# A constant full-array product in every step of a gated recurrence, ahead of TensorE's wait

## Chip, cores and metric

The kernel runs on the 8 cores of one Trainium2 chip. The 8 cores do not talk to each other. The metric is the device time of the slowest core, in microseconds. The engines of a core are TensorE (PE: matmul; PEld: its weight load), VectorE (DVE), ScalarE (ACT), GpSimd (POOL) and SyncE (SP, which issues the DMAs).

## What is computed

The input is `x`, 2 sequences of 2048 tokens with 128 channels. A layer norm with modulation by a condition vector leads into a recurrent attention; its output, gated, is added to `x`; a second modulated layer norm leads into six layers of windowed attention (16 heads of 64, window 32) with feed-forward parts. The change is in the recurrence, whose reference is, per token and head (8 heads, key and value size 64):

```
mem   = 0.9 * mem + dt;  spike = (mem > 0.5);  mem = mem - 0.5 * spike
alpha = sigmoid(at + asp * spike)
beta  = sigmoid(bt + sum(spike * bsp)) ;   (alpha = 1, beta = 0 where no spike is active)
s     = s * alpha[..., None]
pred  = einsum('bhk,bhkv->bhv', kt, s)
s     = s + (beta * kt)[..., None] * (vt - pred)[:, :, None, :]
out   = einsum('bhk,bhkv->bhv', qt, s)
```

`q`, `k`, `v`, the drive `dt` and the gates are products of the convolved, normed input with weight matrices. All data are fp32.

## The kernel before

Each core runs the whole 2048-token stream up to its own 512 tokens (zeros where the stream has not begun) and keeps the last 768 tokens (`REGION`) for the windowed layers. Stages, each behind a barrier: modulation, norm and convolution (to about 100 us of the span), the recurrence (its state steps run from 173 to 766 us), then the gate, the feed-forward of the recurrent block and the six windowed layers.

In the recurrence the stream is cut into 16 groups of 128 tokens (`GROUP`, `NG`). A group has 16 chunks of 8 tokens, taken in pairs: 8 state steps per group, 128 in all. For a chunk pair the sequential rule is turned into matrices ahead of time (`matrices`: small 32x32 and 64x32 tiles of TensorE, four positions of the array one behind the other, `SPREAD`), and the state `S` (128 partitions: two halves of 64 keys; 4 x 64 values) is carried from step to step:

- POOL decays the state: `sd = S * p16` (line 547 is its helper `times`).
- TensorE computes `U` in bank `UQ`: 8 tile products from `vbr` (line 768) and 16 from `S` (line 780); for the last six groups also 16 for the query rows (line 774). It raises `u_mm`.
- DVE masks `U` into `ux`, head by head (line 1469), and raises `ux_ready`.
- TensorE waits for `ux_ready` and computes the update in banks `DS` and `DS1`: 8 products, lhs 32 rows of `kdx`, rhs 128 columns of `ux` (line 789), each with `start=True`. It raises `ds_mm`.
- DVE adds: `S' = sd + ps[DS:DS+2]` (line 1475) and raises `s_ready`, on which the next step's POOL and TensorE work waits. TensorE has passed that wait before it comes to the next step's update, so banks `DS` and `DS1` have been read by then.

Every engine runs one queue in program order, and the order is written out by hand: one period of the loop `for p in range(FIRST_PERIOD, LAST_PERIOD)` holds, for each engine, calls such as `run(state, p - 1, 6)`, between pieces of work on other groups: the matrices of the next group, the projections of the group after it (`fronts`), spikes and gates (`elements`), outputs (`output`, last six groups only). For TensorE, `state(g, 4t)` is the `U` part of step t and `state(g, 4t + 2)` its update; what stands between the two differs with t. Between them are: step 0, two pieces of `matrices` (and an output piece); step 1, one piece of `matrices` (line 736) and three of `elements` (lines 752 and 746), while the long pieces of lines 961 and 965 stand between the update of step 0 and `U` of step 1; step 2, one projection and output pieces; step 3, half a drive projection (line 746) and an output piece; step 4, the query projection and an output piece, both in the last groups only; step 5, a projection, tile products and column sums; step 6, tile products; step 7, tile products, lines 887 and 954 and more, across the period's boundary. DVE's order has the scan of the spikes (lines 1447 and 1460, 512 steps each) between the two state operations. DVE's spike work runs three groups ahead of the state, and so it ends before the last groups' state steps.

Constants used by the change: `s.ident` (128x128 identity) and `s.ones_block` (128x128, ones in the two 64x64 diagonal blocks), both in SBUF since the first stage.

Of the kernel before, what the change touches and what calls it, by code (L numbers as in the profile page):

```python
# [17 lines left out]
DK = 64  # L18
# [368 lines left out]
def recurrence(nc, s):  # L387
# [7 lines left out]
    a, ps = s.a, s.ps  # L395
# [10 lines left out]
    with ExitStack() as c:  # L406
# [68 lines left out]
        UQ, DS, DS1, KB, LINKS, CHAIN, MAT0, MAT1 = range(8)  # L475
# [37 lines left out]
        with nc.Block() as block:  # L513
# [210 lines left out]
            def _(pe):  # L724
# [29 lines left out]
                def state(g, u):  # L754
                    t = u // 4
                    n, par = NP * g + t, g % 2
                    opair = NP * outs(g) + t
                    if u % 4 == 0:
                        if t == 0:
                            pe.wait_ge(q["vrow_in"], 4 * g + 4)  # L760
                            pe.wait_ge(q["wx_ready"], 2 * g + 2)
                        pe.wait_ge(q["s_ready"], n + 1)
                        if gives(g):
                            pe.wait_ge(q["uq_in"], opair)
                            if t == 0:
                                pe.wait_ge(q["qx_ready"], 2 * outs(g) + 2)
                        for k in SPREAD:
                            pe.matmul(U[QUAD[k]], tt[QUAD[k], par, t, :], vbr[QUAD[k], par, t, :], start=True, stop=False,
                                      skip_group_check=True, tile_position=(32 * k, 32 * k))
                        if gives(g):  # L770
                            for j in range(2):
                                for k in SPREAD:
                                    m = 2 * (k % 2) + j
                                    pe.matmul(QS[QUAD[k]], qx[HALF[k // 2], outs(g) % 2, j, t, k % 2, :], S[HALF[k // 2], n % 2, m, :],
                                              start=False, stop=(j == 1), skip_group_check=True,
                                              tile_position=(64 * (k // 2), 32 * k))
                        for j in range(2):
                            for k in SPREAD:
                                m = 2 * (k % 2) + j
                                ins = pe.matmul(U[QUAD[k]], wx[HALF[k // 2], par, j, k % 2, t, :], S[HALF[k // 2], n % 2, m, :],  # L780
                                                start=False, stop=(j == 1), skip_group_check=True,
                                                tile_position=(64 * (k // 2), 32 * k))
                        ins.then_inc(q["u_mm"], 1)
                    elif u % 4 == 2:
                        if t == 0:
                            pe.wait_ge(q["drow_in"], 4 * g + 4)
                        pe.wait_ge(q["ux_ready"], n + 1)
                        for k in SPREAD:
                            ins = pe.matmul(ps[HALF[k // 2], DS + k % 2, 0:2 * DK], kdx[QUAD[k], par, t, :],  # L789
                                            ux[QUAD[k]].rearrange("p m v -> p (m v)"), start=True, stop=True,  # L790
                                            tile_position=(32 * k, 64 * (k // 2)))
                        ins.then_inc(q["ds_mm"], 1)
# [249 lines left out]
                for p in range(FIRST_PERIOD, LAST_PERIOD):  # L1042
                    run(matrices, p - 1, 23)
                    run(elements, p + 1, 2)
                    run(state, p - 2, 30)
                    run(output, p - 2, 0)
                    run(matrices, p, 0)
                    run(state, p - 1, 0)
                    run(output, p - 2, 1)
                    run(matrices, p, 1)  # L1050
                    run(matrices, p, 2)
                    run(state, p - 1, 2)
                    run(matrices, p, 3)
                    run(elements, p + 1, 4)
# [1512 lines left out]
```

## Time and profile before

| | us |
|---|---|
| median of 3 runs | 1505.33 (1502.02 to 1506.59) |
| profiled execution, own time | 1506.13 |
| its span, slowest core (core 6) | 1504.3 |
| spans of the 8 cores | 1492.3 to 1504.3 |
| first and last state update on core 6 | 175.3 and 765.9 |
| mean granted TensorE clock, by core | 0.856 to 0.868 |

The profile is of one execution. An engine's busy time is the union of its instructions; matmuls are pipelined, so that TensorE can be "busy" while its array has room. The granted clock is 1.00 at 2.4 GHz and 0.50 at 1.2 GHz; a value in between is a mean over stretches at the two levels. In a list of waits, "A <- B" says that A's engine sat idle before A until B ended; "issue" is idle time with nothing in the profile to explain it.

### The profile page before, as it was taken

To read this page: it belongs to the slowest core of one execution; us is meant where nothing else is said; L and a number is where in the kernel's file an instruction comes from. 1 tells how busy PE (TensorE), PEld (TensorE's weight loads), DVE (VectorE), ACT (ScalarE), POOL (GpSimd) and SP (SyncE) were. 2 spreads that over 40 slices of the span, in tenths; PEclk is the share of its full clock that TensorE was granted. 3 is DMA by queue.
4 is the path that set the end of the run, shared out by engine and by line. 5 is a ranking of instruction groups with operands and counts; after the bars stand their busy time and mean duration, and the time that the engine had idled before them with its cause. 6 is when DMAs were issued, how large, how long until landed. Compare 5 with 4: busy or idle time off the path is not lost. (4 is left out here: it accounts for less than half of the span.)

```text
span 1504.3 us, 54277 instructions; the slowest of 8 cores (1492.3 to 1504.3 us)
## 1 busy us (share of the span) xinstructions
PE 1193.0 (79%) x22822; PEld 880.8 (59%) x22822; DVE 1170.8 (78%) x3011; ACT 868.2 (58%) x1817; POOL 716.9 (48%) x687
## 2 busy tenths in 40 slices
PE   4045788888888898988875788888888888898875
PEld 2024666666666677766642466666566566665663
DVE  4668898999889898874225899998799888898871
ACT  4135665555556566664323467777677666776662
POOL 0225676666667776667212444443443444344420
PEclk9556787887878888988767899999999999999995
DMA  2300000000000000000023011131131131211010
GB/s 55 63 0 2 3 4 4 3 4 3 4 3 4 3 4 4 5 4 4 4 78 104 11 29 30 30 104 29 29 103 30 29 104 29 82 50 29 18 41 8
DMA packets 23364, 43.18 MB, mean 29 GB/s; under 512 B 4849, under 2 KB 15537, under 8 KB 22354
## 3 DMA queue, kind: packets, MB, share of 16 engines
q1 hardware_dynamic: 23122, 39.71, 9.0%
q8 instruction: 181, 2.97, 0.8%
q14 instruction: 61, 0.50, 0.1%
HBM read 22.27 MB, written 0.26 MB: 15 GB/s over the span
## 5 line engine op out<-in xcount | busy, mean ns | idle before, releaser
L2063 PE MATMUL ps<-layer_wqkv,xs 128*128 128x512 f32 x392 | 191.7, 617 | 20.9 <-DVE k_parts L2347 6.7
L1460 DVE TENSOR_TENSOR_SCAN ps<-small_consts,ps 128x64 f32<-128x64 f32 x512 | 149.9, 293 | 22.9 <-DVE rc_resets L1414 0.9
L547 POOL TENSOR_TENSOR rc_state_decayed<-rc_state,rc_p 128x256 f32<-128x256 f32 x128 | 92.5, 723 | 88.8 <-DVE rc_state L1475 87.6
L2047 POOL TENSOR_TENSOR pr<-pr,rs 128x1024 f32<-128x1024 f32 x32 | 60.8, 1902 | 133.8 <-DVE rs L2417 133.8
L2063 PEld LDWEIGHTS ps<-layer_wqkv,xs 128*128 128x128 f32 x392 | 70.5, 196 | 87.9 <-issue 86.5
L1447 DVE TENSOR_TENSOR ps<-rc_thresholds,ps 128x60 f32<-128x60 f32 x512 | 112.8, 220 | 10.5
L2258 ACT ACTIVATE pt<-ps 64x512 f32<-64x512 f32 x128 | 75.5, 590 | 58.0 <-PE ps L2126 55.7
L2037 POOL TENSOR_TENSOR qr<-qr,q_parts 128x1024 f32<-128x1024 f32 x32 | 76.6, 2394 | 52.3 <-DVE q_parts L2347 52.3
L2041 POOL TENSOR_TENSOR kr<-kr,k_parts 128x1024 f32<-128x1024 f32 x33 | 77.7, 2355 | 47.9 <-DVE k_parts L2347 47.4
L2114 PE MATMUL ps<-kt,qt 128*64 128x64 f32 x2048 | 69.7, 228 | 29.4 <-DVE qt L2409 15.1
L2210 ACT ACTIVATE squares<-ps 128x1024 f32<-128x1024 f32 x65 | 66.5, 1023 | 41.5 <-PE ps L2063 40.4
L789 PE MATMUL ps<-rc_ux,rc_kd_rows 32*64 32x128 f32 x1024 | 67.2, 332 | 28.4 <-DVE rc_ux L1469 25.8
L2114 PEld LDWEIGHTS ps<-kt,qt 128*64 128x64 f32 x2048 | 66.1, 143 | 38.2 <-issue 38.2
L2020 POOL COPY xs<-xa 64x160 f32<-64x160 f32 x33 | 18.9, 574 | 137.1 <-PE ps L2063 78.2
L2386 DVE TENSOR_REDUCE rn<-squares 128x16 f32<-128x1024 f32 x65 | 78.6, 1209 | 0.0
L1475 DVE TENSOR_TENSOR rc_state<-rc_state_decayed,ps 128x256 f32<-128x256 f32 x128 | 53.0, 414 | 31.0 <-PE ps L789 28.5
L2149 PE MATMUL ps<-ot,layer_wo_pairs 128*128 128x128 f32 x512 | 66.3, 284 | 12.8 <-ACT ot L2267 12.8
L2139 PEld LDWEIGHTS ps<-pt,vs 128*64 128x64 f32 x2048 | 63.9, 141 | 18.6 <-issue 16.2
L2149 PEld LDWEIGHTS ps<-ot,layer_wo_pairs 128*128 128x128 f32 x512 | 62.0, 196 | 16.1 <-ACT ot L2267 15.2
L2139 PE MATMUL ps<-pt,vs 128*64 128x64 f32 x2048 | 68.3, 226 | 1.7 <-ACT pt L2258 1.7
L746 PE MATMUL ps<-conv_out,rc_w 128*128 128x128 f32 x304 | 56.7, 332 | 13.1 <-ACT rc_k_raw L1225 12.8
L1469 DVE TENSOR_TENSOR rc_ux<-ps,small_consts 128x128 f32<-128x128 f32 x128 | 36.4, 284 | 38.0 <-PE ps L780 37.6
(321 smaller groups left out, 3496.1 us busy)
## 6 DMA issues: line engine op xcount, KB each, us to landing
vs<-vs SPq DMA_DIRECT2D x33, 384.0 KB, 3.5
layer_wqkv<-in_wqkv SPq DMA_DIRECT2D x6, 1536.0 KB, 8.2
vs<-vs SPq DMA_DIRECT2D x32, 128.0 KB, 3.4
layer_wo_pairs<-in_wo SPq DMA_DIRECT2D x6, 512.0 KB, 8.2
layer_w<-in_w SPq DMA_DIRECT2D x6, 341.0 KB, 7.3
layer_w<-in_w SPq DMA_DIRECT2D x6, 192.0 KB, 6.7
x_stream<-in_x SPq DMA_DIRECT2D x4, 256.0 KB, 5.8
gate_wff<-in_L_attn_Wff SPq DMA_DIRECT2D x3, 256.0 KB, 4.5
```

Source lines behind the costliest of these rows:

```text
L547: return pool.tensor_tensor(out, x, y, ALU.mult)
L789: ins = pe.matmul(ps[HALF[k // 2], DS + k % 2, 0:2 * DK], kdx[QUAD[k], par, t, :], ux[QUAD[k]].rearrange("p m v -> p (m v)"), start=True, ...
L1447: dve.tensor_tensor(at_link(k)[:, :, :, 1:], of_block, at_link(k)[:, :, :, 0:1].broadcast_to([P, 2, 2, NTH]), ALU.is_gt).then_inc(q["above ...
L1460: dve.tensor_tensor_scan(links[:, to:to + SCAN], s.ratios, links[:, link(k):link(k) + SCAN], 0.0, ALU.mult, ALU.add).then_inc(q["resets"], 1)
L2037: pool.tensor_tensor(qr[:], qr[:], t2[:], ALU.add).then_inc(q["q_added"], 1)
L2041: pool.tensor_tensor(kr[:], kr[:], t3[:], ALU.add).then_inc(q["k_added"], 1)
L2063: ins = pe.matmul(ps[:, bank0 + m, :], xs[:, j % 2, HALO:HALO + TILE], wqkv[:, l % 2, col + 512 * m:col + 512 * m + 512], start=True, stop ...
L2114: ins = pe.matmul(ps[HALF[k], S0 + f, 64 * m:64 * m + 64], qt[:, m, n, :], kt[:, m, WIN * n:WIN * n + 2 * WIN], start=True, stop=True)
L2139: ins = pe.matmul(ps[HALF[e], O0 + k, 64 * m:64 * m + 64], vs[:, j % 2, 1 - k, DH * (2 * m + e):DH * (2 * m + e) + DH], pt[:, m, 2 * k + e ...
L2149: ins = pe.matmul(ps[:, O0, 0:TILE], wo[:, PLACE[j][0] % 2, m, :], ot[:, m, :], start=(m == 0), stop=(m == PAIRS - 1))
L2258: act.activation(pt[HALF[f], 4 * h:4 * h + 4, :, f, :].rearrange("p m n i -> p (m n) i"), ps[HALF[f], O0 + h, :].rearrange("p (n i) -> p n ...
L2386: dve.tensor_reduce(dst, heads(sq[:, k, :]), AX_X, ALU.add).then_inc(q["ssq"], 1)
```

## The change

Per state step, TensorE gets one more product, as the first instruction of the update part, ahead of the waits for `drow_in` (step 0 only) and `ux_ready`. The operands are the two constants, the product covers all 128 rows and 128 columns of the array and 128 columns of data, and it is written to the first 128 columns of bank `DS` on all partitions. Four of the eight update products of the step (those with k = 0, 2) then write the same cells with `start=True`, so that the result is not used. No wait, semaphore or other instruction is added, removed or moved.

```
                     elif u % 4 == 2:
+                        pe.matmul(ps[:, DS, 0:2 * DK], s.ident, s.ones_block, start=True, stop=True)
                         if t == 0:
                             pe.wait_ge(q["drow_in"], 4 * g + 4)
                         pe.wait_ge(q["ux_ready"], n + 1)
                         for k in SPREAD:
                             ins = pe.matmul(ps[HALF[k // 2], DS + k % 2, 0:2 * DK], kdx[QUAD[k], par, t, :],
                                             ux[QUAD[k]].rearrange("p m v -> p (m v)"), start=True, stop=True,
                                             tile_position=(32 * k, 64 * (k // 2)))
                         ins.then_inc(q["ds_mm"], 1)
```

## Rows read from the trace of the kernel before

**Rows 1.** The page, 40 slices: DVE's busy tenths, TensorE's granted clock.

```profile
DVE  4668898999889898874225899998799888898871
...
PEclk9556787887878888988767899999999999999995
```

**Rows 2.** Stretches of core 6: busy us by engine, granted clock.

```profile
core 6: us, PE busy (x) PEld busy (x) DVE busy (x) ACT busy (x) POOL busy (x), PEclk, DMA share, GB/s
173.00:432.00 259.00, 221.64 (x6370) 171.21 (x6362) 233.94 (x943) 142.21 (x373) 172.17 (x175) 0.80 0.01 4
432.00:546.00 114.00, 99.98 (x2985) 77.88 (x2983) 102.37 (x404) 71.91 (x180) 81.12 (x82) 0.84 0.02 4
546.00:700.00 154.00, 139.23 (x4538) 111.09 (x4536) 120.87 (x435) 95.72 (x254) 105.54 (x108) 0.89 0.02 4
700.00:766.00 66.00, 53.99 (x1814) 39.98 (x1806) 19.16 (x51) 17.02 (x51) 20.34 (x28) 0.78 0.02 4
```

**Rows 3.** Waits of DVE from 173 to 546 us: us, times, longest.

```profile
DVE rc_au L1529 <- PE ps L954: 3.4, 6, 1.2
DVE rc_state L1475 <- PE ps L789: 3.1, 6, 0.9
DVE rc_ux L1469 <- PE ps L780: 2.3, 6, 0.8
```

**Rows 4.** Waits of DVE from 546 to 766 us.

```profile
DVE rc_ux L1469 <- PE ps L780: 35.3, 29, 3.0
DVE rc_state L1475 <- PE ps L789: 25.3, 23, 3.0
```

**Rows 5.** Waits of the weight load, 173 to 546, then 546 to 766.

```profile
PEld ps L789 <- DVE rc_ux L1469: 27.1, 29, 2.4
...
PEld ps L789 <- DVE rc_ux L1469: 6.4, 10, 1.5
```

**Rows 6.** TensorE's timeline: start us, us, what, idle before.

```profile
332.57 0.71 PE L746 MATMUL ps<-leaky_conv,rc_w 128*128 128x128 f32 x4
333.21 0.45 PE L789 MATMUL ps<-rc_ux,rc_kd_rows 32*64 32x128 f32 x8
...
335.84 0.41 PE L780 MATMUL ps<-rc_state,rc_w_by_head 64*32 64x64 f32 x11 [1.02 <-issue]
337.05 0.45 PE L789 MATMUL ps<-rc_ux,rc_kd_rows 32*64 32x128 f32 x8 [0.79 <-DVE rc_ux L1469]
...
357.48 2.07 PE L961 MATMUL ps<-rc_spk,rc_bsp_blocks 128*128 128x128 f32 x8
359.34 1.92 PE L965 MATMUL ps<-conv_out,rc_wbeta_rep 128*128 128x128 f32 x8
```

**Rows 7.** Weight loads in the recurrence: busy us, mean ns, idle before.

```profile
L961 PEld LDWEIGHTS ps<-rc_spk,rc_bsp_blocks 128*128 128x128 f32 x112 | 23.6, 311 | 0.6
```

**Rows 8.** Stretches around a low clock, columns as in rows 2.

```profile
346.00:348.00 2.00, 1.95 (x148) 1.49 (x136) 1.83 (x8) 1.58 (x4) 2.00 (x3) 0.96 0.00 0
348.00:350.00 2.00, 1.47 (x45) 1.10 (x46) 1.89 (x10) 0.00 (x0) 2.00 (x3) 0.50 0.04 8
362.00:364.00 2.00, 2.00 (x20) 1.78 (x20) 1.86 (x10) 1.78 (x7) 1.99 (x2) 1.00 0.00 0
```

**Rows 9.** Cores 0, 5, 7 in turn, columns as in rows 2.

```profile
173.00:766.00 593.00, 510.04 (x15635) 395.21 (x15634) 470.79 (x1813) 326.50 (x856) 375.93 (x390) 0.84 0.02 4
...
173.00:766.00 593.00, 521.20 (x15544) 405.46 (x15546) 471.56 (x1810) 327.29 (x854) 375.95 (x390) 0.81 0.02 4
...
173.00:766.00 593.00, 514.68 (x15660) 398.12 (x15658) 469.78 (x1818) 329.65 (x860) 375.79 (x391) 0.83 0.02 4
```

**Rows 10.** State updates on cores 0, 5, 7: ns, first, last start.

```profile
L1475 DVE TENSOR_TENSOR rc_state<-rc_state_decayed,ps x128: 405/414/423, 171.6 to 763.0; 128x256 f32<-128x256 f32 x128
...
L1475 DVE TENSOR_TENSOR rc_state<-rc_state_decayed,ps x128: 406/414/423, 171.7 to 768.1; 128x256 f32<-128x256 f32 x128
...
L1475 DVE TENSOR_TENSOR rc_state<-rc_state_decayed,ps x128: 404/414/423, 172.1 to 754.5; 128x256 f32<-128x256 f32 x128
```

More of the change, by code:

```diff
@@ L784, in state @@
                     elif u % 4 == 2:
+                        pe.matmul(ps[:, DS, 0:2 * DK], s.ident, s.ones_block, start=True, stop=True)
                         if t == 0:
```

## The prediction

> **What bounds the kernel now.** I read the slices of the page first, then the stretches, then who waits for whom, then TensorE's timeline around a wait. The page [rows 1] shows what this change can touch: the recurrence's state steps lie in slices 5 to 21, where DVE mostly stands at 8 and 9 tenths, and the granted clock of TensorE at 6 to 9 tenths; from slice 24 on the clock is at 9 nearly throughout. All 128 additions lie there, and a barrier ends it, so that the rest moves as a block.
>
> The recurrence has three parts [rows 2]. From 173 to 546 us (ten groups) DVE is busy 336.3 of 373 us (233.94 + 102.37), and of its idle time only 3.4 + 3.1 + 2.3 = 8.8 us are waits of some length for TensorE at the three places shown [rows 3]. So DVE sets the pace there, and TensorE, busy 321.6 us, waits for it. From 546 to 700 us DVE has 120.9 us of work in 154 and PE 139.2: TensorE's queue is the nearer bound. From 700 to 766 us DVE's spike work is over (19.2 us busy in 66), and the chain TensorE, DVE, TensorE, DVE alone is left. In these two stretches DVE waits 35.3 + 25.3 us for the two products of the state step [rows 4].
>
> The new product stands ahead of a wait, but TensorE doesn't always wait there. The weight load of the masked rows' products sat idle for DVE 29 times in the 80 steps up to 546 us (27.1 us), and 10 times in the 48 steps after it (6.4 us) [rows 5]. In 89 of 128 steps other work keeps TensorE busy until the rows are ready.
>
> **What one product costs.** It is a 128x128 by 128x128 fp32 product, and the recurrence has many of these. At the full clock four of line 746 move the start of line 789 by 0.64 us (332.57 to 333.21), 0.16 us each; at the half clock the eight of line 961 take 1.86 us up to line 965 (357.48 to 359.34), 0.23 us each [rows 6]. At the mean clock here (0.78 to 0.89) I take 0.18 us. The whole addition is 128 x 0.18 = 23 us of TensorE's time, between 20.5 and 29.4 us by the two prices.
>
> A queue of such products is pipelined, and a single one between tile products might be less so. In rows, line 746 is followed by tile products within the 0.16 us counted, and the loads of line 961 last 311 ns each [rows 7] at a spacing of 0.23 us, so a load lies beside the product ahead of it. The Trainium skill (TensorE: Matmul & The Clock Gate, Part 3, The mechanism) says that a weight load overlaps with matmuls in flight only when their row groups differ, which the full array never allows; by that rule each product would cost its load too. That spacing, shorter than one load, speaks against it. By the rule the price would be about 0.31 + 0.23 = 0.54 us and the 38 exposed steps of the later part alone would add 20 us.
>
> **What of it reaches the end.** Where TensorE waits for the rows, the product lies in the wait. In the timeline line 780 starts its last 11 products at 335.84 us and line 789 comes at 337.05 after 0.79 us of idle time [rows 6]; 0.16 to 0.23 us fit. That covers 39 of 128 steps. If that cover were gone they would add 39 x 0.18 = 7 us.
>
> From 546 us on, 48 - 10 = 38 products go straight on a queue that sets the end: 38 x 0.18 = 6.8 us. Not all of it arrives, as DVE or POOL is late at a few steps; I take 6.
>
> Up to 546 us, 80 - 29 = 51 products make TensorE later by 9.2 us in all, but each wait for DVE lets it catch up. DVE sees it only in its waits for PE, 6 + 6 + 6 at three places [rows 3]. They lie mostly around the turn of a period, where the late steps follow each other, so that 18 x 0.18 = 3.2 us is a fair size. I take 3.5, between 0 and 9.2. The cost together is 9.5 us, and its bounds are 0 (all of it absorbed) and 29.4 us (all on the path at the half clock).
>
> **What it may give back: the clock.** TensorE is at the half clock in stretches. From 348 to 350 us it is at 0.50 after a stretch, 346 to 348 us, at 0.96, in which it ran 148 products, nearly all small tiles, and was busy 1.95 of 2 us; from 362 us it is at 1.00 after the 16 full-array products of lines 961 and 965, which fill TensorE's queue from 357.48 us on [rows 6, 8]. The engine ran small tiles before the fall and products over the full array before the rise, and the added product is of the second kind. The Trainium skill (TensorE: Matmul & The Clock Gate, Part 1) says the default state is throttled and activity releases it; by that rule the sum would have a gain in it as rival 1 does, and the trace agrees for the rise at 362 us.
>
> How much? The best comparison is inside the kernel: from 432 us on, each group also has the query projection (4 such products) and its column sums (2 of double width), which is as much full-array work per group as the 8 new products, with tile products beside it. The clock is 0.80 before and 0.84 after [rows 2]. I take +0.04 for the whole recurrence.
>
> What 0.04 is worth comes from the cores, which run the same program at clocks of their own luck. Core 0 at 0.84 against core 5 at 0.81 is 510.04 against 521.20 us of PE's busy time [rows 9], and 763.0 - 171.6 = 591.4 against 768.1 - 171.7 = 596.4 us from first to last state update [rows 10]: 5.0 us for 0.03. Core 7 at 0.83 needed 754.5 - 172.1 = 582.4, 14.0 us less than core 5 for 0.02. So 0.04 is worth 6.7 us by the one and 28 us by the other. The second holds other luck too, and part of the relation runs the other way (a stall makes a stretch thin and the clock fall), so I take 9 us, near the lower. Bounds: 0 and 28.
>
> **The sum.** 9.5 - 9 = +0.5 us on the profiled execution's own 1506.13 us, 1506.6 us; that execution is 0.8 us above the median of the runs, so 1505.8, say 1506 us. PE's load of 23 us is nearly what the clock takes out of PE's busy time (11.16 us for 0.03, so 15 us for 0.04). My own range for this case is 1501 to 1511. A measurement of this kernel can tell about 0.3% (4.5 us) from no change, which is nearly that range.
>
> **The rivals.**
>
> 1. The clock wins. For it: the clock is 0.89 from 546 to 700 us where the full-array work is thickest, so +0.04 need not be the end; and every fall that is avoided speeds up the products behind it. At +0.07 (the 0.90 of the best stretch, not the 0.83 of the whole) and 9 us per 0.04 it gives 16 us; with less cost in those steps (0.16 for 0.18 us, 8.5) the sum is -7.5: 1498 us. It decides once the mean of the recurrence passes about 0.88. Against it: up to 546 us DVE's waits for PE are 8.8 us in all on core 6 [rows 3], so that a faster PE can win little there.
>
> 2. The late steps pay in full and the clock stays. Mechanism: in steps 0, 1, 5, 6 and 7 other work fills the gap, and the product stands ahead of the eight products that DVE's state update waits for. From 546 us all 48 cost 0.23 us, 11 us, and before that DVE's waits pass on 3.5 us as above: 14.5 us, 1520 us. It decides once the clock's mean rises by less than 0.01. Against it: the stage with more full-array work has the higher clock [rows 2].
>
> 3. Nothing arrives: all products are hidden by waits and the clock doesn't change. That is the time of before, 1505 us, inside my own range. It is unlikely to be the reason, as 38 exposed products stand on the late chain.
>
> The rule on weight loads above would end at 1506 + 20 - 6 = 1520 us or more, beside rival 2.
>
> **Chances.** The forecast 0.36; rival 3, which a measurement can't tell from it, 0.06; rival 1, 0.30; rival 2, 0.22; the unhidden load 0.06. So faster by over 0.3% 0.30, within it 0.41, slower by over it 0.29 (a little of the forecast's case falls beyond the bound). The range reaches to both rivals: 1495 to 1519 us.
>
> **What the changed profile would show.** 128 more PE instructions and loads, at 0.16 to 0.23 us of spacing. Cost right: DVE's waits at lines 1469 and 1475 from 546 us on (60.6 us before) grow by some 6 us if the clock is set aside, and up to 546 us DVE's busy share stays near 0.90. Clock right: granted clock between 173 and 766 us about 0.87 for 0.83, with fewer stretches at 0.50. It is wrong to the fast side if that mean is 0.90 or more and the state updates of the cores take 580 us or less from first to last; wrong to the slow side if the clock doesn't move and the last 220 us get longer by more than 8 us. A new row of idle time before line 789 that no DVE instruction ends would point to the load.

## The result and the profile after

The change makes the kernel slower by 0.8% (a small effect, but its interval leaves out 1): 1517.18 us (median of 8 runs, 1514.31 to 1558.25) against 1504.07 us (median of 8, 1500.27 to 1511.73), ratio 1.0081 with a 95% interval of 1.0053 to 1.0109. The ratios here leave disturbed runs out, so they differ a little from the quotients of medians. The clock rose as forecast, and the time got longer all the same.

The page of the changed kernel, its row of busy times, the slices of DVE and of the granted clock (columns as before), and the row of the queue that brings instructions (packets, MB, share):

```profile
PE 1227.2 (81%) x23078; PEld 913.0 (60%) x23078; DVE 1171.3 (77%) x3011; ACT 869.7 (57%) x1817; POOL 715.9 (47%) x687
...
DVE  4578988888889888873234799998799888898871
...
PEclk8557787777889989988877799999999999999995
...
q8 instruction: 183, 3.00, 0.8%
```

PE was at x22822 before: 256 more matmuls and 256 more loads, not 128. An fp32 product is two loads and two matmuls in the records here. DVE's work is unchanged.

Core 6 of the changed kernel in the stretches of [rows 2], the last one up to its own last state update, and then from 173 to 766 us:

```profile
173.00:432.00 259.00, 233.20 (x6425) 182.96 (x6424) 230.61 (x931) 142.26 (x371) 171.66 (x175) 0.83 0.01 4
432.00:546.00 114.00, 100.10 (x2971) 79.31 (x2970) 102.92 (x404) 72.17 (x180) 80.58 (x82) 0.90 0.02 4
546.00:700.00 154.00, 138.62 (x4280) 112.12 (x4279) 117.42 (x419) 92.79 (x243) 102.59 (x105) 0.92 0.02 4
700.00:772.00 72.00, 64.85 (x2178) 49.73 (x2177) 22.65 (x61) 20.59 (x62) 22.99 (x31) 0.83 0.02 4
...
173.00:766.00 593.00, 532.00 (x15716) 421.03 (x15716) 471.84 (x1806) 326.97 (x852) 376.59 (x389) 0.87 0.02 4
```

Against [rows 2] the clock is higher by 0.03 to 0.06 in every stretch, and yet up to 432 us PE is busy 11.6 us longer (233.20 for 221.64) and DVE gets less done (230.61 for 233.94).

The new product itself on core 6 (ns least, median, most; first and last start), and the last state updates of the changed kernel on cores 0 and 2, the longest and the shortest:

```profile
L785 PEld LDWEIGHTS ps<-small_consts x256: 186/190/338, 169.7 to 771.0; 128*128 128x128 f32 x128
L785 PE MATMUL ps<-small_consts x256: 272/275/582, 169.7 to 771.1; 128*128 128x128 f32 x128
...
L1476 DVE TENSOR_TENSOR rc_state<-rc_state_decayed,ps x128: 403/420/423, 170.5 to 778.6; 128x256 f32<-128x256 f32 x128
...
L1476 DVE TENSOR_TENSOR rc_state<-rc_state_decayed,ps x128: 402/417/423, 171.1 to 768.0; 128x256 f32<-128x256 f32 x128
```

From first to last state update that is 608.1 and 596.9 us, where the three cores of [rows 10] had 591.4, 596.4 and 582.4. The waits of DVE for the two products of the state step from 546 us on (A waited for B: us, times, longest), core 6, to hold against [rows 4]:

```profile
DVE rc_state L1476 <- PE ps L790: 37.9, 32, 3.4
DVE rc_ux L1470 <- PE ps L780: 34.8, 33, 4.4
```

The wait for the update's products, 25.3 us before, is 37.9 us. The wait for `U` is as it was.

To see where the loss lies, I took from the traces of all eight cores how long each group (0 to 15) took: from the start of its first state update to the start of the next group's first, for group 15 to that of its own last. The table has the mean of the cores, and its difference to the kernel before; the sum runs to the end of the last update. "Clock" is the mean granted clock and "PE" the difference of PE's busy time, both between the first and the last state update. Each row is one execution; the sum of a row is good to some 3 us by my estimate, as the cores of one kernel alone spread over 14 us. The ratios of the experiments are against the kernel before as it ran beside them, with medians of 1505.01 to 1508.79 us, so that their times are not to be held against 1504.07 us.

| kernel | ratio (95% interval) | groups 0-9 | 10-12 | 13 | 14-15 | sum | clock | PE |
|---|---|---|---|---|---|---|---|---|
| before | 1 | 368.6 | 127.3 | 37.3 | 56.3 | 589.9 | 0.830 | 512.7 |
| the change | 1.0081 (1.0053 to 1.0109) | +5.6 | +5.8 | +5.5 | -2.6 | +14.3 | 0.867 | +26.9 |
| one column | 1.0129 (1.0091 to 1.0166) | +7.7 | +3.2 | +5.2 | +3.7 | +19.8 | 0.814 | +35.0 |
| quarter of the rows | 1.0192 (1.0146 to 1.0238) | +10.4 | +6.0 | +5.0 | +8.3 | +29.7 | 0.823 | +58.7 |
| one tile, one column | 1.0071 (1.0051 to 1.0091) | +3.6 | +3.6 | +4.2 | -0.3 | +11.1 | 0.834 | +16.2 |
| steps 2, 3, 4 | 1.0047 (1.0025 to 1.0069) | -1.6 | +0.2 | +4.3 | +0.1 | +3.1 | 0.850 | +5.8 |
| steps 0, 1, 5, 6, 7 | 1.0079 (1.0051 to 1.0106) | +10.3 | +0.6 | +0.6 | -4.0 | +7.4 | 0.857 | +17.3 |
| ten early groups | 1.0027 (1.0002 to 1.0052) | +6.6 | -1.4 | -0.3 | -2.0 | +2.9 | 0.854 | +14.1 |
| six late groups | 0.9997 (0.9976 to 1.0018) | +1.0 | +0.4 | +3.3 | -4.8 | -0.2 | 0.855 | +6.3 |
| four in step 4, early | 1.0019 (0.9990 to 1.0048) | +0.2 | -0.9 | +4.3 | -2.7 | +0.9 | 0.853 | -0.6 |
| before, padded | 1.0025 (0.9993 to 1.0057) | +0.6 | -0.6 | +4.4 | -0.4 | +3.9 | 0.832 | -0.1 |
| the change, padded | 1.0053 (1.0025 to 1.0081) | +7.3 | +3.3 | +0.1 | -0.2 | +10.5 | 0.864 | +27.1 |
| late groups, padded | 1.0014 (0.9987 to 1.0041) | +2.0 | +4.1 | +0.2 | -1.6 | +4.6 | 0.847 | +9.9 |
| four in step 4, and late | 1.0009 (0.9984 to 1.0035) | +2.1 | +3.4 | +0.3 | -1.8 | +4.0 | 0.862 | +12.2 |

The row of the change shows what must be explained: TensorE's busy time grows by 26.9 us at a higher clock, the early groups lose although DVE set their pace, and one group, number 13, is longer by 5.5 us all by itself: it takes 36.0 to 38.3 us on the eight cores of before and 41.8 to 44.0 us on those of the change.

### The profile page after: what moved, and what is told of

Read it like the earlier page. It is cut to its first block and busy times, and to the rows that moved or that the text cites. A ratio compares the mean times of both kernels' runs of the same rounds, so it can differ in the third digit from the quotient of the medians.

```text
span 1515.4 us, 54789 instructions; the slowest of 8 cores (1501.7 to 1515.4 us)
## 1 busy us (share of the span) xinstructions
PE 1227.2 (81%) x23078; PEld 913.0 (60%) x23078; DVE 1171.3 (77%) x3011; ACT 869.7 (57%) x1817; POOL 715.9 (47%) x687
## 5 line engine op out<-in xcount | busy, mean ns | idle before, releaser
L1448 DVE TENSOR_TENSOR ps<-rc_thresholds,ps 128x60 f32<-128x60 f32 x512 | 112.7, 220 | 10.5
L2140 PEld LDWEIGHTS ps<-pt,vs 128*64 128x64 f32 x2048 | 63.9, 141 | 18.6 <-issue 16.2
L1252 ACT ACTIVATE rc_be<-ps,rc_bbeta 128x128 f32<-128x128 f32 x64 | 18.2, 368 | 88.1 <-PE ps L966 88.1
```

Of the source, the lines that this page charges most:

```text
L1448: dve.tensor_tensor(at_link(k)[:, :, :, 1:], of_block, at_link(k)[:, :, :, 0:1].broadcast_to([P, 2, 2, NTH]), ALU.is_gt).then_inc(q["above ...
L2140: ins = pe.matmul(ps[HALF[e], O0 + k, 64 * m:64 * m + 64], vs[:, j % 2, 1 - k, DH * (2 * m + e):DH * (2 * m + e) + DH], pt[:, m, 2 * k + e ...
```

## Experiments

Two theories stood against each other at first: that the product costs its time in TensorE's queue where TensorE is late (Q), and that its full-array load among small tiles is the cost (L). A third (F) came from group 13: the added instructions shift the places in the stream at which TensorE stops with nothing to wait for.

### What in the product costs: one column, a quarter of the rows, one tile

Label e1_one_column:

```
-pe.matmul(ps[:, DS, 0:2 * DK], s.ident, s.ones_block, start=True, stop=True)
+pe.matmul(ps[:, DS, 0:1], s.ident, s.ones_block[:, 0:1], start=True, stop=True)
```

> The product stays at all 128 steps with its full weight load, but only 1 column of constants is streamed instead of 128. Theory Q (what costs is the time that the product takes in TensorE's queue at the steps where TensorE is late, streaming above all; part of it is bought back by the clock): the streaming goes, and so does most of the clock's gain, clock about 0.83 between 173 and 766 us, time 1504 to 1509. Theory L (the full-array weight load between tile products is the cost): as the changed kernel or worse, 1517 to 1524, since the clock's gain goes and the load stays. Theory F (the longer instruction stream moves the stalls named issue, above all in the group that became 5.5 us longer): 1510 or more, with the same long group 13.

Measured: 1525.35 us, ratio 1.0129, clock 0.814. With almost nothing left to stream the kernel is slower than with the whole product. Q in its first form falls; L's range, 1517 to 1524, is just missed.

Label e4_quarter_rows:

```
+pe.matmul(ps[:, DS, 0:2 * DK], s.ident[QUAD[0]], s.ones_block[QUAD[0]], start=True, stop=True,
+          tile_position=(0, 0))
```

> The product at all 128 steps, 128 columns out and 128 columns streamed, but over 32 rows of the array instead of 128 (lhs and rhs are the first 32 partitions of the constants). It takes as long in the queue, but is a quarter of the array's work. Theory Q: the cost stays, the clock's gain shrinks (clock 0.83 to 0.85): 1517 to 1525, slower than the change. If the clock's gain was worth nothing, the same time as the change at a lower clock, 1515 to 1519. Theory L (a load that covers all rows has to wait for the tiles in flight): cheaper than the change, 1507 to 1513.

Measured: 1536.39 us, ratio 1.0192, clock 0.823. L's forecast for this one falls too: a load over a quarter of the rows is no cheaper. Q had the direction, but its range of 1517 to 1525 is missed by 11 us.

Label e9_tiny_tile:

```
+pe.matmul(ps[QUAD[0], DS, 0:1], s.ident[QUAD[0], 0:32], s.ones_block[QUAD[0], 0:1], start=True, stop=True,
+          tile_position=(0, 0))
```

> All 128 steps get a product of one 32x32 tile with one column: as many instructions as the change, hardly any load or streaming, no gain of clock. Theory Q with the load as the cost (one column over the full array took 19 us): nearly all of that goes, 1504 to 1509. Rival on instructions: as the kernel with one column or the change, 1515 to 1525, or at least group 13 longer by 5 us, 1509 to 1512.

Measured: 1513.84 us, ratio 1.0071, with group 13 at +4.2 us. It lies above Q's range and above the rival's 1509 to 1512. Even this one isn't free.

The timelines say why. Here is TensorE at two places of the same period (start us, duration, what, number of records): behind tile products at the half clock, and behind four records of line 746 at the full clock. First the kernel before:

```profile
356.02 0.34 PE L729 MATMUL ps<-rc_kd,rc_kcb 64*32 64x16 f32 x10 [0.63 <-issue]
356.29 0.70 PE L789 MATMUL ps<-rc_ux,rc_kd_rows 32*64 32x128 f32 x8
...
363.27 0.61 PE L746 MATMUL ps<-rc_aus,rc_wad 65*128 65x128 f32 x4
363.81 0.45 PE L789 MATMUL ps<-rc_ux,rc_kd_rows 32*64 32x128 f32 x8
```

The changed kernel:

```profile
353.77 0.60 PE L729 MATMUL ps<-rc_kd,rc_kcb 64*32 64x16 f32 x32
354.30 0.79 PE L785 MATMUL ps<-small_consts 128*128 128x128 f32 x2
355.03 0.70 PE L790 MATMUL ps<-rc_ux,rc_kd_rows 32*64 32x128 f32 x8
...
362.00 0.61 PE L746 MATMUL ps<-rc_aus,rc_wad 65*128 65x128 f32 x4
362.45 0.39 PE L785 MATMUL ps<-small_consts 128*128 128x128 f32 x2
362.76 0.45 PE L790 MATMUL ps<-rc_ux,rc_kd_rows 32*64 32x128 f32 x8
```

The one with one column:

```profile
356.23 0.58 PE L785 MATMUL ps<-small_consts 128*128 128x1 f32 x2
356.74 0.70 PE L790 MATMUL ps<-rc_ux,rc_kd_rows 32*64 32x128 f32 x8
...
364.13 0.28 PE L785 MATMUL ps<-small_consts 128*128 128x1 f32 x2
364.34 0.45 PE L790 MATMUL ps<-rc_ux,rc_kd_rows 32*64 32x128 f32 x8
```

The one with a quarter of the rows:

```profile
358.55 0.79 PE L785 MATMUL ps<-small_consts 32*128 32x128 f32 x2
359.27 0.70 PE L791 MATMUL ps<-rc_ux,rc_kd_rows 32*64 32x128 f32 x8
...
365.82 0.61 PE L746 MATMUL ps<-rc_aus,rc_wad 65*128 65x128 f32 x4
366.36 0.48 PE L785 MATMUL ps<-small_consts 32*128 32x128 f32 x2
366.77 0.45 PE L791 MATMUL ps<-rc_ux,rc_kd_rows 32*64 32x128 f32 x8
```

And the one with a tile of one column:

```profile
358.02 0.26 PE L785 MATMUL ps<-small_consts 32*32 32x1 f32 x2
358.21 0.70 PE L791 MATMUL ps<-rc_ux,rc_kd_rows 32*64 32x128 f32 x8
```

From line 746 to the update's products it takes 0.54 us before, 0.76 with the product and 0.95 with a quarter of the rows. Among tiles at the half clock the product holds the queue for 0.73 us (354.30 to 355.03), and 0.51 us of that stay with one column of data (356.23 to 356.74), 0.19 us with a tile. Over all cores of the changed kernel, the median from the product's first record to its second is 112 ns at the full clock behind full-array products, 213 ns behind tiles, and 373 ns behind tiles at the half clock, and from its second record to line 790 it is 205 and 351 ns at the two clocks. In place of one spacing there are three: in the trace of before the record ahead of line 789 is followed by it after 205 ns (line 746), 109 ns (tiles, full clock) or 141 ns (tiles, half clock). So one product adds 112 + 113 + 205 - 205 = 0.22 us, 109 + 213 + 205 - 109 = 0.42 us, or 141 + 373 + 351 - 141 = 0.72 us. The spacing of 112 ns stands where the records before are full-array too; the product changes the shape once ahead of it and once behind it, and there the spacings are longer. That isn't the streaming: with one column the two records are 31 ns apart behind full-array products and 133 ns behind tiles, again 0.10 us more. That the loads of 190 ns, hidden elsewhere, come to light at these changes is my reading; no run shows it apart from the shape.

### Which steps and which groups

Four kernels (e2_waited_steps, e3_busy_steps, e5_early_groups, e6_late_groups) put one condition each before the product of the change, in this order:

```
+                        if t in (2, 3, 4):
+                        if t not in (2, 3, 4):
+                        if not gives(g):
+                        if gives(g):
                             pe.matmul(ps[:, DS, 0:2 * DK], s.ident, s.ones_block, start=True, stop=True)
```

> The full product in steps 2, 3 and 4 of each group only, where the trace of before has TensorE waiting for the masked rows in the first ten groups. Theory Q: 48 products, nearly all hidden up to 546 us, about 18 on the late chain (18 x 0.18 = 3 us) against 3/8 of the clock's gain (+0.015 of clock, -3 us): 1501 to 1507. Theory L: the same or 2 us more. Theory F: 96 instructions less than a third of the change, anywhere from 1503 to 1512.

> The full product in steps 0, 1, 5, 6 and 7 only, where TensorE comes late. Theory Q: 80 products, all on the queue, nearly the whole loss of the change and 5/8 of the clock's gain: 1514 to 1522. Theory L: the same. Theory F: between before and the change without regard to the steps, 1508 to 1514.

Measured: 1511.12 us (ratio 1.0047) and 1518.06 us (1.0079). The first lies outside Q's range and in F's, the second in Q's. In the early groups the two come apart as expected, -1.6 against +10.3 us in the traces: there a product costs where TensorE is late and nothing where it waits. In the late groups they don't: group 13 is long with steps 2 to 4 and not with the others, the wrong way round for Q.

> The full product in the ten early groups only (80 products). Theory Q as mended by the first runs (a product costs the queue 0.22 us behind full-array work, 0.42 us behind tiles and 0.72 us there at the half clock, its loads included; the queue sets the pace only from 546 us on): the changed kernel's recurrence was longer by 4 us up to group 7 and by 13 us after it, so this gives 1507 to 1511, with groups 10 to 12 as before. Rival (the longer instruction stream moves the stalls named issue): group 13 is 4 to 5 us longer here too, although it has no product.

> The full product in the last six groups only (48 products). Theory Q as mended: most of the loss, 1511 to 1517, groups 0 to 8 as before to 0.5 us each. The rival on instructions: group 13 depends on the number of instructions ahead of it, so it should come out unlike the changed kernel's +5.5 us.

Measured: 1508.89 us (1.0027) and 1502.33 us (0.9997, no change). Both missed parts of what I expected. With products in the early groups alone, group 13 is as before (-0.3 us). With products in the late ones alone, the recurrence is no longer than before: +0.4 us in groups 10 to 12, +3.3 in 13, -4.8 in 14 and 15. That is cost less gain. In groups 10 to 15 the clock is at 0.912 for 0.845, in the last two at 0.910 for 0.738 (mean of the cores), and it is there that the time gets shorter. Core 6 in the last stretch of [rows 2], with the late products alone:

```profile
700.00:766.00 66.00, 55.14 (x1790) 41.36 (x1785) 20.56 (x51) 18.13 (x53) 14.70 (x23) 0.89 0.02 4
```

So the late products pay for themselves here, and what they cost without the clock's gain isn't shown. The early groups, which I had priced at 3.5 us, lose 6.6 us with the gain already taken off (clock 0.847 for 0.821), and the steps that cost there are those in which TensorE comes late (0, 1, 5, 6 and 7, as the pair of runs before showed). The two halves don't add up to the change: 2.9 - 0.2 = 2.7 us of 14.3 in the traces, and 0.24% of 0.81% in time.

The next one (e7_step4_four) puts four products where TensorE waits longest:

```
+                        if t == 4 and not gives(g):
+                            for _ in range(4):
+                                pe.matmul(ps[:, DS, 0:2 * DK], s.ident, s.ones_block, start=True, stop=True)
```

> Four full products in step 4 of the ten early groups, none elsewhere. TensorE sits idle there for about 2 us per group before the masked rows are ready, and four products take 4 x 0.22 us. Theory Q: nothing lies on the queue, and 40 products raise the clock a little (+0.01 to +0.02 between 173 and 766 us): 1499 to 1505, the case in which the idea pays. Rival (any such product costs about 0.15 us wherever it stands): 40 x 0.15 = 6 us, 1511.

Measured: 1507.78 us, ratio 1.0019 (0.9990 to 1.0048), no difference that can be measured. The clock rises by 0.02 without any cost in the early groups (+0.2 us, PE -0.6 us), and group 13 is 4.3 us longer, with no added product in it or in the three groups before it. The time lies between what Q (1499 to 1505) and the rival (1511) gave. That left F.

### The stalls named issue

In the trace of before I numbered TensorE's records (loads, matmuls and its other instructions) in order of time on every core. 167 times on eight cores in the recurrence TensorE sat idle for more than 0.6 us with nothing to wait for. All 167 come at a number whose remainder by 256 lies from 176 to 191. In the changed kernel it is 167 of 167, in the padded one of before 191 of 192. So they belong to a place in the program, not to the work. The page of before has the row of the queue:

```profile
q8 instruction: 181, 2.97, 0.8%
```

2.97 MB in 181 packets are 16.4 KB each. The Trainium skill (TensorE: Matmul & The Clock Gate, Part 2, Step-by-step) gives a matmul instruction 64 bytes, by which a packet is 256 instructions. The 512 instructions of the change make 183 packets, two more, which agrees. The times of the packets agree too: in the kernel before all 167 stalls ended 1.23 to 1.64 us after a packet of this queue had ended (1.17 to 1.57 us for the 167 of the changed kernel), while of the 220 other idle times of that length, which end with another engine's work, 14% fall into 1.2 to 1.65 us. So I take them for waits for instructions, and any instruction put in ahead moves all later stalls to other work. Ahead of group 13 the kernels have these numbers of additional instructions (4 per product), with what is left by 256:

| kernel | ahead of group 13 | remainder | group 13, us |
|---|---|---|---|
| before | 0 | 0 | 0 |
| steps 0, 1, 5, 6, 7 | 260 | 4 | +0.6 |
| ten early groups | 320 | 64 | -0.3 |
| six late groups | 96 | 96 | +3.3 |
| steps 2, 3, 4 | 156 | 156 | +4.3 |
| four in step 4, early | 160 | 160 | +4.3 |
| one tile; one column; quarter; the change | 416 | 160 | +4.2; +5.2; +5.0; +5.5 |

The last kernels tested that directly, with tile products of one column at the head of TensorE's queue, where it waits for weights:

```
+                for _ in range(40):
+                    pe.matmul(ps[QUAD[0], DS, 0:1], s.ident[QUAD[0], 0:32], s.ones_block[QUAD[0], 0:1], start=True, stop=True,
+                              tile_position=(0, 0))
                 pe.wait_ge(q["spike_in"], 16)
```

(40 in e10_pad_before and e12_late_padded, 24 in e11_pad_change.)

> The kernel before, with 160 instructions of TensorE ahead of the recurrence: 40 products of one 32x32 tile and one column (each two loads and two matmuls in the records), at the head of TensorE's queue, where it waits for weights anyway. The state steps get no product at all. In the traces so far every stall named issue of over 0.6 us stands at one place in each block of 256 instructions of TensorE's order, so these instructions only move the stalls. Theory F (group 13 is long by 4 to 5 us where 96 to 160, or 256 more than that, instructions have been put in ahead of it): group 13 longer by 3.5 to 5 us, group 12 by 1, total 1507 to 1511. Theory Q alone: nothing changes, 1504 to 1506, group 13 within 1 us.

> The change, with 96 instructions (24 tile products) ahead of the recurrence, so that 104 x 4 + 96 = 512 instructions are in ahead of group 13, two whole blocks of 256. Theory F: group 13 falls from +5.5 to about +1 us, total 1511 to 1515. Theory Q alone: as the change, 1515 to 1519, group 13 still at +5.

Measured: group 13 is 4.4 us longer in the kernel before with nothing but the padding, and 0.1 us longer in the change where it had been 5.5. F holds for group 13, on all cores' mean. The stalls inside the group add up to 2.4 us per core before and 5.9 with padding, 3.8 us in the change and 1.5 with padding. In time: 1513.25 us, ratio 1.0025 (0.9993 to 1.0057), and 1515.60 us, ratio 1.0053 (1.0025 to 1.0081); the second's interval overlaps with that of the unpadded change, so that the times alone would not have shown it. The group's first two state updates on core 6 and the stalls on PE between them; before:

```profile
674.49 0.42 DVE L1475 TENSOR_TENSOR rc_state<-rc_state_decayed,ps 128x256 f32<-128x256 f32 x1 [1.79 <-PE ps L789]
...
681.76 0.42 DVE L1475 TENSOR_TENSOR rc_state<-rc_state_decayed,ps 128x256 f32<-128x256 f32 x1 [2.05 <-PE ps L789]
```

before with padding:

```profile
668.09 0.42 DVE L1478 TENSOR_TENSOR rc_state<-rc_state_decayed,ps 128x256 f32<-128x256 f32 x1 [0.84 <-PE ps L789]
670.17 0.38 PE L729 MATMUL ps<-rc_qc,rc_kd 64*32 64x16 f32 x24 [1.76 <-issue]
...
677.35 0.42 DVE L1478 TENSOR_TENSOR rc_state<-rc_state_decayed,ps 128x256 f32<-128x256 f32 x1 [2.05 <-PE ps L789]
```

the change:

```profile
677.27 0.42 DVE L1476 TENSOR_TENSOR rc_state<-rc_state_decayed,ps 128x256 f32<-128x256 f32 x1 [1.79 <-PE ps L790]
679.41 0.56 PE L729 MATMUL ps<-rc_qc,rc_kd 64*32 64x16 f32 x26 [1.83 <-issue]
...
687.48 0.42 DVE L1476 TENSOR_TENSOR rc_state<-rc_state_decayed,ps 128x256 f32<-128x256 f32 x1 [2.27 <-PE ps L790]
```

the change with padding:

```profile
677.45 0.42 DVE L1479 TENSOR_TENSOR rc_state<-rc_state_decayed,ps 128x256 f32<-128x256 f32 x1 [0.95 <-PE ps L790]
...
683.55 0.42 DVE L1479 TENSOR_TENSOR rc_state<-rc_state_decayed,ps 128x256 f32<-128x256 f32 x1 [2.31 <-PE ps L790]
```

The step takes 7.3 and 6.1 us where no stall falls into it, 9.3 and 10.2 us where one of 1.8 us does, on the tile products of line 729 that stand ahead of `U`.

Two versions were to profit from this: the late groups alone with 160 padding instructions, and, without padding,

```
+                        if gives(g) or t == 4:
+                            for _ in range(1 if gives(g) else 4):
+                                pe.matmul(ps[:, DS, 0:2 * DK], s.ident, s.ones_block, start=True, stop=True)
```

> The full product in the last six groups only, with 160 instructions ahead of the recurrence (160 + 96 = 256 ahead of group 13). Without them this version was as fast as before, with group 13 longer by 3.3 us. Theory F: group 13 as before, total 1498 to 1503, the fastest yet; but the ten early groups now run at the moved stalls, which may cost 1 to 2 us. Theory Q alone: 1502 to 1506 as without them.

> Four full products in step 4 of the ten early groups, and one in every step of the last six; 160 + 96 = 256 instructions ahead of group 13 with no padding. Both parts alone were within 0.2% of before, each with a long group 13. If the parts add and theory F holds: early groups +0.3 us, groups 10 to 12 +1, group 13 about 0, groups 14 and 15 -4: 1500 to 1504. Theory Q alone: 1504 to 1509.

Measured: 1512.31 us, ratio 1.0014, and 1508.43 us, ratio 1.0009, both no difference that can be measured. Group 13 comes right (+0.2 and +0.3 us), as F says, but group 11 is now longer by 4.3 and 4.0 us. Ahead of group 11 both have a remainder of 192, as has the padded change, where it is longer by 3.5 us; in the unpadded change (96) it is 2.0, with the steps 0, 1, 5, 6, 7 (220) -0.3. The stalls have moved to a place that is as bad. Both expectations of a gain were wrong; no version found here beats the kernel before.

## Why the prediction was right or wrong

The forecast was 1506 us in a range of 1495 to 1519, no change as the likeliest at 0.41 and slower at 0.29. The time is inside the range, near its end, and outside the 1501 to 1511 us that I gave for the forecast's own case; the kernel is slower, which was the less likely side. That the wide range holds it is in part luck, as it was drawn for rivals whose stories didn't happen, and the stalls were in none of them. By its steps:

1. *What bounds the kernel.* DVE sets the pace up to 546 us, and TensorE's queue after it. The first held only on the whole: products at TensorE's late steps cost the early groups 10.3 us (e3), so TensorE's lateness reaches DVE there far more than the 8.8 us of waits in [rows 3] let me think. The update products' waits on core 6 up to 546 us are 9.6 us after, for 3.1 before.

```profile
DVE rc_state L1476 <- PE ps L790: 9.6, 14, 2.0
```

2. *The price of one product,* 0.18 us between 0.16 and 0.23. This is the step that failed, by about two. In [rows 6] I took four and eight records of lines 746 and 961 for as many products; an fp32 product is two records, so the same rows give 0.32 and 0.46 us. The trace after has PE's busy time up by 26.9 us with a clock that should have taken 15 us off: some 42 us for 128 products, 0.33 us each, where I had 23 us in all. The same slip made [rows 6] show "11 products" of line 780, which are 11 records, and it stands in the description ahead of the prediction: by the code, with one product for each of the four places in `SPREAD`, the update is 4 products (8 records), of which the two with k = 0, 2 write over the new product's cells, and `U` is 4 and 8 (8 and 16 records). With 0.33 for 0.18 us my cost of 9.5 us would have been 17, and the sum +8 instead of +0.5, by the same estimate.

3. *The load beside the product.* I held a spacing shorter than one load [rows 7] against the rule of the Trainium skill (TensorE: Matmul & The Clock Gate, Part 3, The mechanism) that loads overlap only where the row groups differ. That spacing was of records of one shape; the rule doesn't hold there, and the measured 112 ns with loads of 190 ns say so. Where the shape changes, the product does cost more: 213 ns for 112, and 205 ns to the next tile product. My own 0.54 us for that case lies between the measured 0.42 and 0.72.

4. *What reaches the end.* 6 us from the late 38 steps and 3.5 us from the early 51, before the clock's gain. For the early groups it was too little: alone they lose 6.6 us in the traces with the gain taken off (e5). For the late ones no run settles it: alone they come out even (e6, -0.2 us), at a clock that rose by 0.067 there, so that 6 us of cost may be in it and paid back. The sign that I had named for this term, DVE's waits for the two products from 546 us on, grew by 12.1 us (72.7 for 60.6), twice my 6, with group 13's stalls in them.

5. *The clock.* +0.04 was forecast, and it went from 0.830 to 0.867 in the mean of the cores. This step was right, and for the reason given: with one column, which leaves the instruction and its load in place, the clock stays low (0.814). The comparison of stretches inside the kernel before [rows 2] was a good guide.

6. *What the clock is worth,* 9 us for 0.04. It can only be bounded. The kernel with one column holds the queue 0.11 to 0.21 us less per product than the change and is still 5.5 us longer in the recurrence at a clock lower by 0.053. In proportion 0.037 is then worth about 4 us at the least, give or take the 3 us of a row; if all of the queue time saved there, 14 to 27 us, had counted, it would be 14 us or more. These are estimates, and 9 is not refuted.

7. *The rivals.* The second has nearly the time (1520 us) but not the story: its condition was a clock that doesn't rise. The clock rose, and the late steps alone didn't lengthen the kernel. The first had its clock only in part (0.867 for 0.90), the third's unchanged clock didn't come either, and the unhidden load was there only in part (0.42 and 0.72 us among tiles, 0.22 us elsewhere, for 0.54). None had the stalls: about 5 of the 14.3 us are group 13, whose stall fell on the way to `U` because 416 instructions had been put in ahead of it.

Of the 14.3 us in the traces, then, some 5 us are the moved stalls of group 13, shown by the padding. The 5.6 us of the early groups are the queue's time at TensorE's late steps less the clock's gain, shown by the pairs of steps and of groups. Groups 14 and 15 give 2.6 us back. What stays open are the 5.8 us of groups 10 to 12: neither half of the change has them (-1.4 us with the early products, +0.4 with the late ones), and kernels with the stalls moved lie between -0.9 and +4.1, so that no run divides them into queue and stalls. Open too is what the late products cost without the clock's gain.

## What to carry to other kernels

Count records before pricing: divide a row's number by the products in the code, and price a small product from rows where it stands between the same neighbours, since among tiles most of its price stayed when all but one of its columns went (0.51 of 0.73 us at the half clock). The full-array product raised TensorE's clock here, and it cost the early groups nothing only where the engine was seen to wait; its gain must be larger than what it moves, as every added instruction shifted the places where TensorE waits for instructions. So compare a change to a long unrolled program with a padded copy of the kernel before you believe a difference of half a per cent.

## What was not expected of the hardware

- TensorE's long stalls without a releaser all stood at the same place of a block of 256 of its instructions, 167 of 167 in the kernel before, 0.6 to 2.1 us each, and each ended 1.23 to 1.64 us after a packet of the instruction queue. Moving them by 160 instructions changed one group of 37.3 us by 4.4 us.
- A product of one tile and one column, two loads and two matmuls, still held the queue 0.19 us at the half clock (358.02 to 358.21) and cost 0.7% when put into each of 128 steps; some 4 of its 11 us are again group 13.
- A product over 32 rows of the array wasn't cheaper than one over 128: 0.72 and 0.73 us among tiles at the half clock, and behind full-array products dearer by 0.19 us (0.95 for 0.76), with less clock given back.
